# Key sums inside the KV matmuls, array halves and quarters for linear attention, and another order of VectorE's work

## The diff under test

- KV: 16 matmuls, one for each head, each 64 columns of stationary K on one half of the array's columns, with 64 columns of V and two columns of ones as the moving side. So the key sums come out beside KV in pKV and are added up over a sequence in PSUM. The 8 matmuls against a column of ones, their sums in pC and VectorE's zacc go. The wait for pC moves from KV to the V projection.
- Den and num: 8 matmuls of 64x64 on the four quarters of the array, all between the two halves of the Q block, instead of 4 of 128x128 on block-diagonal operands. The rows of wo are loaded in the order that this gives the heads. A and F2 wait for the logarithm of den ahead of their first half, and for the product ahead of their second.
- VectorE: the input's statistics and u0 move to the middle of the slot, the two products with 1/den alternate with phi of Q, the bias add stands directly ahead of A's residual add, and F2's residual add closes the slot that computed it instead of opening the next.
- Rings: 5 buffers for the input tiles (4 before), 4 for the output tiles (5 before). SyncE's issues follow VectorE's new order.

```diff
-NX = 4
-NY = 5
+NX = 5
+NY = 4
...
+HEADS = ((0, 2), (3, 1))
...
-        vb = sb("vb", [P, D], BF16)
+        vb = sb("vb", [P, 2 * 8, 66], BF16)
...
-        kvz = sb("kvz", [P, 8, P], BF16)
-        zrep = sb("zrep", [P, 8, P], BF16)
+        kvz = sb("kvz", [P, 8, HD], BF16)
+        zrep = sb("zrep", [P, 8, HD], BF16)
...
-        pKV = es.enter_context(nc.psum_tensor("pKV", [P, 8, P], F32))
-        pZ = pC[:, 0, 0:8]
+        pKV = es.enter_context(nc.psum_tensor("pKV", [P, 2, 512], F32))
+        pKv = pKV[:, :, 0:264].rearrange("p b (c e) -> p b c e", e=66)
...
-            e.memset(ones_col[:, :], 1.0).then_inc(gMem, 1)
-            e.memset(kvz[:, :, :], 0.0).then_inc(gMem, 1)
-            e.memset(zrep[:, :, :], 0.0).then_inc(gMem, 1)
+            e.memset(vb[:, :, HD:66], 1.0).then_inc(gMem, 1)
...
-                    e.dma_start(out=wo[:, c, :], in_=woT[c * P:(c + 1) * P, :]).then_inc(gWo, 16)
+                    for half, head in enumerate(HEADS[c % 2]):
+                        head = 4 * (c // 2) + head
+                        e.dma_start(out=wo[half * HD:(half + 1) * HD, c, :],
+                                    in_=woT[head * HD:(head + 1) * HD, :]).then_inc(gWo, 16)
...
+        def phi_q(v, q, k):
+            c = 2 * (q % 4) + k
+            v.wait_ge(sEQ, 2 * q + k + 1)
+            vsync(v, v.tensor_scalar(eq[:, k, :], eq[:, k, :], 1.0, None, ALU.min))
+            v.scalar_tensor_tensor(phiQ[:, (2 * q + k) % 4, :], pA[:, k, :], bq1[:, c:c + 1],
+                                   eq[:, k, :], ALU.add, ALU.max).then_inc(vQ, 1)
+
         @block.vector
...
-                o = i - 1 - LO
-                if 0 <= o < NT:
-                    v.wait_ge(tF2, o + 1)
-                    v.scalar_tensor_tensor(yt[:, o % NY, :], flat(pC), 0.5, yt[:, o % NY, :],
-                                           ALU.mult, ALU.add).then_inc(vY3, 1)
...
-                    v.wait_ge(tKV, z + 1)
-                    if z % NJ == 0:
-                        v.tensor_copy(zacc[:, :], pZ).then_inc(vZ, 1)
-                    else:
-                        v.tensor_tensor(zacc[:, :], pZ, zacc[:, :], ALU.add).then_inc(vZ, 1)
-                    v.wait_ge(vZ, z + 1)
                     if z % NJ == NJ - 1:
                         s = z // NJ
+                        v.wait_ge(tKV, z + 1)
                         if s == 0:
-                            v.wait_ge(gMem, 6)
                             v.wait_ge(gBias, 64)
                         if s >= 1:
                             v.wait_ge(tN, 2 * NJ * s)
-                        vsync(v, v.tensor_tensor(bz[:, :, :], bvb[:, :, :],
-                                                 zacc[:, :].unsqueeze(2).broadcast_to([P, 8, HD]), ALU.mult))
-                        for r in (0, HD):
-                            v.tensor_tensor(kvz[r:r + HD, :, r:r + HD], pKV[r:r + HD, :, r:r + HD],
-                                            bz[r:r + HD, :, :], ALU.add)
-                        v.tensor_copy(zrep[0:HD, :, 0:HD], zacc[0:HD, :].unsqueeze(2).broadcast_to([HD, 8, HD]))
-                        v.tensor_copy(zrep[HD:P, :, HD:P],
-                                      zacc[HD:P, :].unsqueeze(2).broadcast_to([HD, 8, HD])).then_inc(vKvz, 1)
+                        for b in range(2):
+                            c4 = slice(4 * b, 4 * b + 4)
+                            zb = pKv[:, b, :, HD:HD + 1].broadcast_to([P, 4, HD])
+                            v.tensor_tensor(bz[:, c4, :], bvb[:, c4, :], zb, ALU.mult).then_inc(vBz, 1)
+                            v.tensor_copy(zrep[:, c4, :], zb)
+                            v.wait_ge(vBz, 2 * s + b + 1)
+                            kv = v.tensor_tensor(kvz[:, c4, :], pKv[:, b, :, 0:HD], bz[:, c4, :], ALU.add)
+                        kv.then_inc(vKvz, 1)
...
+                a = i + LX
+                if 0 <= a < NT:
+                    v.wait_ge(dX[a % NX], 16 * (a // NX + 1))
+                    bn_two(v, 0, xt[:, a % NX, :])
+                    if a >= 2:
+                        v.wait_ge(sR1, a - 1)
+                    aggr(v, 0, mv1[:, a % 2, :]).then_inc(vMv1, 1)
+                n, q = i - LN, i - LQ
...
+                    phi_q(v, q, 0)
+                if 0 <= n < NT:
...
+                    v.tensor_tensor(attnfm[:, (n // 4) % 2, 2 * (n % 4), :], pB[:, 1, :], rd[:, 0, :],
+                                    ALU.mult).then_inc(vAt, 1)
+                if 0 <= a < NT:
+                    v.wait_ge(sR1, a + 1)
+                    if a >= 2:
+                        v.wait_ge(dU0T[a % 2], 16 * (a // 2))
+                    v.tensor_scalar(u0[:, a % 2, :], xt[:, a % NX, :], mv1[:, a % 2, 0:1], rs1[:, a % 2, :],
+                                    ALU.subtract, ALU.mult).then_inc(vU0, 1)
...
+                if 0 <= q < NT:
+                    phi_q(v, q, 1)
+                t = i - LA
                 if 0 <= t < NT:
+                    v.wait_ge(dY1i[t % NY], 16 * (t // NY + 1))
+                    v.tensor_tensor(yt[:, t % NY, :], yt[:, t % NY, :], bob[:, :], ALU.add).then_inc(vYb, 1)
...
-                a = i + LX
-                if 0 <= a < NT:
-                    v.wait_ge(dX[a % NX], 16 * (a // NX + 1))
-                    bn_two(v, 0, xt[:, a % NX, :])
-                    if a >= 2:
-                        v.wait_ge(sR1, a - 1)
-                    aggr(v, 0, mv1[:, a % 2, :]).then_inc(vMv1, 1)
+                o = i - LO
+                if 0 <= o < NT:
+                    v.wait_ge(tF2, o + 1)
+                    v.scalar_tensor_tensor(yt[:, o % NY, :], flat(pC), 0.5, yt[:, o % NY, :],
+                                           ALU.mult, ALU.add).then_inc(vY3, 1)
...
-        def rden(e, den, dst):
-            sn[0] += 1
-            e.activation(dst, den, AF.Ln, bias=epsa[:, :]).then_inc(sC, 1)
-            e.wait_ge(sC, sn[0])
+        def rden(e, den, dst, k):
+            e.activation(dst, den, AF.Ln, bias=epsa[:, :]).then_inc(sLd, 1)
+            e.wait_ge(sLd, k)
...
+                        e.copy(vb[:, 8 * h:8 * h + 8, 0:HD],
+                               pC[:, h, :].rearrange("p (g e) -> p g e", e=HD)).then_inc(sV, 1)
+                a = i + LX
+                if 2 <= a < NT:
+                    rstd1(a)
...
+                    e.wait_ge(gBias, 64)
+                for k in range(2):
+                    if 0 <= q < NT:
...
-                    rden(e, pC[:, 0, :], rd[:, 1, :])
+                    if k == 0 and 0 <= n < NT:
+                        e.wait_ge(tN, 2 * n + 1)
+                        if n >= 1:
+                            e.wait_ge(vAt, 2 * n)
+                        rden(e, pB[:, 0, :], rd[:, 0, :], 2 * n + 1)
+                        rden(e, pC[:, 0, :], rd[:, 1, :], 2 * n + 2)
...
                     e.wait_ge(sV, 2 * z + 2)
                     if z % NJ == 0 and z > 0:
                         e.wait_ge(vKvz, z // NJ)
-                    if i > LN:
-                        e.wait_ge(vAt, 2 * (i - LN))
-                    if i > LO:
-                        e.wait_ge(vY3, i - LO)
-                    for c in range(8):
-                        e.matmul(pKV[:, c, :], ek[:, c * P:(c + 1) * P], vb[:, c * P:(c + 1) * P],
-                                 start=(z % NJ == 0 and c % 4 == 0), stop=(z % NJ == NJ - 1 and c % 4 == 3),
-                                 skip_group_check=True)
-                        mm = e.matmul(pZ[:, c:c + 1], ek[:, c * P:(c + 1) * P], ones_col[:, 0:1],
-                                      start=True, stop=True, skip_group_check=True)
+                    for hd in range(16):
+                        r, c = HD * (hd % 2), hd // 2
+                        mm = e.matmul(pKv[r:r + HD, c // 4, c % 4, :], ek[:, hd * HD:(hd + 1) * HD], vb[:, hd, :],
+                                      start=(z % NJ == 0 and c % 4 == 0), stop=(z % NJ == NJ - 1 and c % 4 == 3),
+                                      tile_position=(0, r), skip_group_check=True)
                     mm.then_inc(tKV, 1)
...
+                    if i > LN:
+                        e.wait_ge(vAt, 2 * (i - LN))
+                    if i > LO:
+                        e.wait_ge(vY3, i - LO)
                     if i >= 1:
-                        e.wait_ge(vZ, i)
+                        e.wait_ge(sV, 2 * i)
                     for h in range(2):
                         proj_half(e, pC[:, h, :], lambda c: u1fm[:, i % NU, c, :], wv, h).then_inc(tV, 1)
...
-                    for k in range(2):
+                for k in range(2):
...
-                if 0 <= n < NT:
-                    e.wait_ge(sV, 2 * upto(i + 1))
-                    e.wait_ge(vZ, upto(i))
-                    if i > LO:
-                        e.wait_ge(vY3, i - LO)
-                    c = 2 * (n % 4) + 1
-                    e.matmul(pC[:, 0, :], zrep[:, c, :], phiQ[:, (2 * n + 1) % 4, :], start=True, stop=True)
-                    e.matmul(pC[:, 1, :], kvz[:, c, :], phiQ[:, (2 * n + 1) % 4, :],
```

(98 more changed lines are left out.)

## The computation

```python
def _layernorm(x, axis=-1, eps=1e-5):
    m = jnp.mean(x, axis=axis, keepdims=True)
    v = jnp.var(x, axis=axis, keepdims=True)
    return (x - m) / jnp.sqrt(v + eps)

def attn(x, Wq, bq, Wk, bk, Wv, bv, Wo, bo):      # 16 heads of 64
    Q, K, V = (heads(x @ W.T + b) for each of the three)
    Q, K = elu(Q) + 1, elu(K) + 1
    KV = jnp.einsum('bhnd,bhne->bhde', K, V)
    out = jnp.einsum('bhnd,bhde->bhne', Q, KV)
    Z = K.sum(axis=2)
    norm = jnp.einsum('bhnd,bhd->bhn', Q, Z)[..., None] + 1e-6
    return merge_heads(out / norm) @ Wo.T + bo

ffn = lambda x, w: jnp.einsum('bsi,oi->bso', x, jnp.sign(w))

x = x + 0.5 * ffn(_layernorm(x), w)
x = x + attn(_layernorm(x), Wq, bq, Wk, bk, Wv, bv, Wo, bo)
x = x + 0.5 * ffn(_layernorm(x), w)
```

## Where the time went without the edit

| what | value |
|---|---|
| time, median of 3 runs | 1612.5 us (lowest 1611.6) |
| the profiled execution's own time | 1610.93 us |
| span of its slowest core (core 4) | 1609.4 us |
| other cores | 1597.5 to 1606.0 us |
| TensorE matmul busy | 1461.3 us, 91% of the span |
| VectorE busy | 1113.9 us, 69% |
| ScalarE busy | 490.4 us, 30% |
| chain that ended last, shares | TensorE 56%, VectorE 25%, issue 8%, DMA 7% |

### Profiler output for the unedited kernel

One profiled execution on the slowest core, in us unless ns is written; L12 is line 12 of the kernel. 1 busy time (PEld: TensorE's weight loads), 2 busy tenths in 40 slices (PEclk: granted clock), 3 DMA queues, 4 the chain that ended last, 5 costly groups with the idle time before them and its releaser, 6 DMA issues.

```text
span 1609.4 us, 24563 instructions; the slowest of 8 cores (1597.5 to 1609.4 us)
## 1 busy us (share of the span) xinstructions
PE 1461.3 (91%) x7424; PEld 667.4 (41%) x7424; DVE 1113.9 (69%) x1750; ACT 490.4 (30%) x969; POOL 157.5 (10%) x289
## 2 busy tenths in 40 slices
PE   0598899899999999999999999999999987999987
PEld 0243344444444444444444444444444433444433
DVE  1475566768777777777777778777777746677765
ACT  2032222343233323323332332233223322333420
POOL 1011111010001000100100010101010100010000
PEclk9799999999999999999999999999999999999999
DMA  9877877455555554654555455556656522344334
GB/s 229 166 190 150 189 195 178 112 138 143 160 128 165 147 142 138 170 142 128 158 144 156 130 168 143 137 147 170 142 130 156 120 96 86 98 138 131 113 103 131
DMA packets 255934, 233.61 MB, mean 145 GB/s; under 512 B 209408, under 2 KB 209408, under 8 KB 255808
## 3 DMA queue, kind: packets, MB, share of 16 engines
q1 hardware_dynamic: 222336, 121.67, 33.3%
q0 software_dynamic: 33472, 110.38, 21.8%
HBM read 106.17 MB, written 83.89 MB: 118 GB/s over the span
## 4 chain that ended last, share of the span: by engine, by line
PE 56%; DVE 25%; issue 8%; DMA 7%; ACT 2%; SPq 1%; DVEq 1%; ACTq 0%
PE pB L446 25%; PE pC L446 12%; PE pA L530 11%; DVE st L247 5%; DVE yt L344 5%; DVE st L248 4%; DVE yt L259 4%; DMA u0fm<-u 4%; PE pA L446 4%; DMA xt<-x 2%; PE pKV L481 2%; DVE u L361 2%; SPq L183 1%; DVE yt L317 1%; DVE mv L251 1%
## 5 line engine op out<-in xcount | busy, mean ns | idle before, releaser
L374 ACT ACTIVATE ln<-mv,epsc 128x1 f32<-128x1 f32 x192 | 56.6, 295 | 814.9 <-DVE mv L251 814.9
L446 PE MATMUL pA<-sw,u0fm 128*128 128x512 bf16 x1008 | 238.6, 392 | 41.8 <-DMA u0fm<-u 30.3
L446 PE MATMUL pB<-wqo,attnfm 128*128 128x512 bf16 x1024 | 234.3, 382 | 7.4 <-DVE attnfm L323 7.3
L446 PE MATMUL pC<-sw,u2fm 128*128 128x512 bf16 x1024 | 234.3, 382 | 4.9 <-DVE yt L259 4.9
L446 PE MATMUL pB<-wk,u1fm 128*128 128x512 bf16 x1024 | 234.6, 383 | 0.0
L530 PE MATMUL pA<-u1q,wqo 128*128 128x512 bf16 x1024 | 234.0, 382 | 0.0
L446 PE MATMUL pC<-wv,u1fm 128*128 128x512 bf16 x1024 | 231.4, 379 | 1.3 <-DVE zacc L272 1.3
L446 PEld LDWEIGHTS pA<-sw,u0fm 128*128 128x128 bf16 x1008 | 100.2, 100 | 172.5 <-issue 63.5
L446 PEld LDWEIGHTS pB<-wqo,attnfm 128*128 128x128 bf16 x1024 | 99.6, 98 | 134.6 <-issue 19.8
L446 PEld LDWEIGHTS pC<-sw,u2fm 128*128 128x128 bf16 x1024 | 100.6, 98 | 128.6 <-issue 10.0
L530 PEld LDWEIGHTS pA<-u1q,wqo 128*128 128x128 bf16 x1024 | 100.9, 99 | 123.0 <-issue 3.9
(11 more groups left out here) (64 smaller groups left out, 1422.1 us busy)
## 6 DMA issues: line engine op xcount, KB each, us to landing
xt<-x SPq DMA_DIRECT2D x64, 512.0 KB, 4.7
y1scr<-xt POOLq DMA_DIRECT2D x64, 512.0 KB, 6.4
yt<-y1scr POOLq DMA_DIRECT2D x64, 512.0 KB, 4.3
out<-yt SPq DMA_DIRECT2D x64, 512.0 KB, 5.1
u1scr<-u1fm POOLq DMA_DIRECT2D x64, 256.0 KB, 2.3
u1q<-u1scr POOLq DMA_DIRECT2D x64, 256.0 KB, 3.7
wqo<-wfT SPq DMA_DIRECT2D x8, 512.0 KB, 11.4
wk<-wkT POOLq DMA_DIRECT2D x1, 2048.0 KB, 23.8
```

Source lines behind the costliest of these rows:

```text
L446: mm = e.matmul(dst, lhs(c), w_sb[:, c, h * 512:(h + 1) * 512], start=(c == 0), stop=(c == 7))
```

## Measured

Faster: a run takes 3.9% less time than it did.

The kernel after takes 1551.4 us (median), before 1612.05: ratio 0.9605, 95% interval 0.9566 to 0.9644, faster by 4%. One run of before (1761.1 us) and one of after (1776.5) fell in a disturbed state of the chip: they count in the medians and are left out of the ratio.

The account below looks back on a forecast made before the run. The prediction took TensorE to set the pace, busy 192.18 of 200 us. Waits 48, KV 15, den and num 28, less 20 for layout changes, gave 71 us saved, so 1541 us, range 1495 to 1588.

Parts of the forecast that it names:

- the wait of TensorE ahead of KV: Ahead of the KV matmuls: 43.3 us in 41 waits for VectorE's final residual add should go whole.
- That VectorE can follow: VectorE, with a quarter of the stretch from 800 to 1000 us free, should follow a slot shortened by 5%.
- KV on halves: KV with its key sums: sixteen 66-column matmuls on two halves take 0.40 instead of 0.64 us a tile, 15 us saved.
- the price for changes of the array's layout: Four layout changes a tile on TensorE: 0.16 us each if it empties, 41 us in all, half counted, 20 us lost.
- Den and num on quarters: Den and num matmuls: two steps of 0.22 us instead of four, on four quarters at once, 28 us saved.
- The wait for phiQ: TensorE's 10.0 us of waits for phiQ mostly go; with the KV wait, 48 of 53.3 us counted as saved.
- The way to a slower kernel that the prediction named: TensorE: serial quarters 56 us, KV weight loads 61, drains 41, less 53 of waits: 1717 us; slower by over 2%: 0.07.

## Afterwards

### Why the prediction was right

It said 1541 us, in a range of 1495 to 1588, faster; the kernel took 1551.4. The forecast gain was 71 us, the measured one 61.

The main cause is the wait of TensorE ahead of KV, 43.3 us in 41 slots before and nothing after, as forecast. It came from two things together: KV needed pC, into which the key sums went, and VectorE's add that frees pC came late. The change mends both, and either is enough to take the wait away, the new order all but 6.0 us of it. With KV as before and all the rest new the kernel took 1560.4 us, with VectorE's order and rings as before and all the rest new 1552.6, and only with both undone did the wait return (43.2 us) and the time rise to 1609.5. The reason that the prediction gave, that the key sums leave pC and V asks for it one K projection later, is therefore right, as it is enough by itself, but it is not the only one. That VectorE can follow, as predicted, is right too: TensorE is now busy 198.86 of 200 us in the steady part, and a slot fell from 23.22 (867.91 to 891.13 from A to A before) to 21.92 us. A slot of the kernel before (slowest core):

```profile
851.60 3.62 PE L446 MATMUL pA<-sw,u0fm 128*128 128x512 bf16 x16
856.05 0.22 PE L481 MATMUL pKV<-vb,ek 128*128 128x128 bf16 x1 [0.83 <-DVE yt L259]
...
856.69 3.61 PE L446 MATMUL pB<-wk,u1fm 128*128 128x512 bf16 x16
...
867.91 3.62 PE L446 MATMUL pB<-wqo,attnfm 128*128 128x512 bf16 x16
...
891.13 3.62 PE L446 MATMUL pB<-wqo,attnfm 128*128 128x512 bf16 x16
```

Of these 1.30 us the wait is 0.98 (F to K took 5.09 us before, 851.60 to 856.69, and 4.11 in the kernel with KV alone put back, which does not wait in these slots), KV 0.11 and den with num 0.20.

The sizes of the packed matmuls came out about right. One term had the wrong sign, and one gain was not in the sum. That the sum still came within 10 us of the measured gain is in part luck: on core 0 the entry to the second phase lost 15.0 us and the drain gained 23.5, and neither was forecast.

*KV on halves: 15 us forecast, or 5 less its share of the price for changes of the array's layout (2 x 0.08 x 64 = 10); 7 measured, price included.* F's first matmul to K's first took 4.00 us, with the old KV and no wait 4.11: 0.11 x 64 = 7 us. By itself KV was put at 0.40 us, a figure with no row behind it, and takes 0.45 (877.51 to 877.96) where it took 0.64.

*Den and num on quarters: 28 us forecast, or 18 less the same price; 13 measured, price included* (4.32 us from Q to A with four full matmuls, 4.12 with eight quarters). The quarters do run at once: the second four start 0.24 us behind the first, and Q goes on 0.32 us behind them. The price of a change of layout was put at 0.08 us on average (half of 0.16). It shows in the steps: F to KV takes 877.51 - 873.96 = 3.55 us where F to a full matmul takes 3.45, so 0.10; Q's eight matmuls to den 820.92 - 819.10 = 1.82 where they take 871.86 - 870.13 = 1.73 ahead of full matmuls, so 0.09; and the last step of the quarters is 0.32 where the step between them is 0.24, so 0.08 on the way back. The Trainium skill, page TensorEngine Tiling (Array Packing), Key Properties, states that changing the tiling mode drains TensorE while tiles of one mode work in parallel; the trace agrees, as a change costs these 0.08 to 0.10 us and the four quarters start within 0.01 us; that the array empties wholly, for which the prediction reckoned 0.16, it does not show. Taken together, KV, den and num and the price were forecast at 23 us and gave 20.

*The wait for phiQ: mostly gone by the forecast; doubled in fact, 10.0 to 20.8 us.* This is the step of the prediction that failed: it took the wait to go because VectorE makes phiQ ahead of its last adds. But VectorE now makes the second phiQ behind two products, u0 and an exponential that ScalarE runs behind its four operations on den, and in the slots where Q already runs but A and F2 do not yet, F stands directly behind Q. With VectorE's order alone put back the wait is 14.7 us, and 14.7 with KV put back as well, so some 6 of the 10.8 us are the order's and the rest came with the new place of den and num. A slot of the kernel before, and below it one of the kernel after (slowest cores):

```profile
313.27 3.61 PE L446 MATMUL pA<-sw,u0fm 128*128 128x512 bf16 x16 [1.81 <-DVE phiQ L335]
```

```profile
328.97 0.75 DVE L259 SCALAR_TENSOR_TENSOR phiQ<-pA,bq,eq 128x512 bf16<-128x512 f32 x1
...
329.87 5.30 PE L440 MATMUL pA<-sw,u0fm 128*128 128x512 bf16 x16 [3.41 <-DVE phiQ L259]
```

And the busy time over that F (us, PE, PEld, DVE, ACT, POOL, granted clock, DMA share, GB/s):

```profile
329.87:335.10 5.23, 5.23 (x17) 1.90 (x17) 0.00 (x0) 0.00 (x0) 0.00 (x0) 0.67 0.50 130
```

The idle time is 3.41 us where it was 1.81, and the F behind it runs at a mean granted clock of 0.67 and takes 5.30 us instead of 3.61. So such a slot pays twice, for the longer wait and for the clock behind it. On core 0 the wait grew from 10.0 to 21.2 us, and five F's behind it took 5.0 to 6.0 us where one did before (5.3), about 7 us more together. In all, the stretch from tile 15 to 24 lost 15.0 us (173.6 to 188.6, core 0). With VectorE's order put back it was 179.0, so 9.6 of them are the order's.

*Not in the sum: the drain, 23.5 us gained.* Behind the last K projection core 0 needed 264.0 us before and 240.5 after; with VectorE's order and rings put back, 262.5. There F, K and V no longer stand between F2 and the next den, and with the order put back the residual add made den wait for pC, 17.1 us in 15 slots, against 1.7 us in 2 with the new order. The kernel before had other waits there: TensorE waited 21.4 us in the drain on core 0, 7.0 of them with A for the product with 1/den in 15 slots, against 8.1 us after, and its matmuls were busy 237.3 us against 228.1. On core 0 the new order wins 22 us in the drain and loses 9.6 at the entry. Put back alone it moved the whole time by 1 us only (ratio 0.9629 against 0.9605, within the noise). A run's time is that of its slowest core, and in the kernel after that core was held up in the first stretch; why the 12 us do not show in the whole time stays open. In sum, core 0 gained 57.4 us in the steady part, 23.5 at the drain and 4.0 in the first stretch and lost 15.0 at the entry, together 69.9. The slowest core gained 61 (1609.4 to 1548.0): core 7 of the kernel after reached tile 15 at 271.4 us, core 0 at 255.7.

The way to a slower kernel that the prediction named, with quarters one after another and unhidden weight loads, did not occur: four quarters share a step, and KV's 16 matmuls with their loads take 0.44 us.

### What to carry to other kernels

A wait has a demand and a supply: what asks for the buffer too early and what frees it too late. Where a change mends both, undo each alone before either is given the credit; here KV without pC took the whole wait of 43.3 us away and the new order all but 6.0 of it. Beside the new KV the new order added nothing in the steady part (847.5 us against 845.4 without it); beside the new order the new KV still won 10 (857.8 to 847.5), 4 of them its shorter matmuls and 4.5 the rest of the wait. The order is enough only as long as another block, here F, stands between the add and the matmuls that ask for it.

Judge an engine's new order by stage: on one core the same order won 22 us in the drain and lost 10 at the entry, where other stages that hid its latency were missing. Packed matmuls save what the overlapped steps say less the cost of entering and leaving the layout, here 0.08 to 0.10 us a change, so group those of one layout and compare whole blocks from start to start.

### What the runs showed of the hardware

Idle time of TensorE had different costs. Behind 1.81 us of it the F of before ran at its full pace (3.61 us for 16 matmuls); behind 3.41 us the F of after took 5.30 us with a mean granted clock of 0.67, between the two levels of 1.2 and 2.4 GHz. The Trainium skill, page TensorE: Matmul & The Clock Gate, Part 1, states that idle time of TensorE brings its clock down to the lower of these levels; the clock of 0.67 agrees. The length of the idle time does not settle it alone. In the kernel before an F behind 2.00 us on core 4 took 5.30 us, and one behind 2.02 us on core 0 took 3.61. In the kernel with VectorE's order put back one core (7) shows both behind the same 3.02 us:

```profile
286.10 3.61 PE L444 MATMUL pA<-sw,u0fm 128*128 128x512 bf16 x16 [3.02 <-DVE phiQ L338]
...
304.23 5.30 PE L444 MATMUL pA<-sw,u0fm 128*128 128x512 bf16 x16 [3.02 <-DVE phiQ L338]
```

What decides between them stays open.

In three of the four runs on which the ratio of the kernel after rests, two neighbouring cores of one die (6 and 7, or 4 and 5) had a mean clock of 0.967 to 0.970 beside 0.982 to 0.986 on the others. In the profiled run the difference lies between 60 and 260 us, where the granted clock was 0.83 on core 7 and 0.97 on core 0, and core 7 reached tile 15 later by 15.7 us. That the clock is the reason for these 15.7 us is not shown: in the kernel with KV put back core 7, at a mean clock of 0.982, reached tile 15 at 270.4 us too. The runs of the experiments, and those of before beside them, have no such pair. Since the run's time is that of its slowest core, the pair may hide some us of the gain; the one of the four without a pair was the fastest, 1543.1 us. Whether the kernel or that chip causes it stays open.
